# Probabilities and values two steps behind the scores in masked cross attention and self attention

**Trace summary.** One profiled execution on the slowest core, in us unless ns is written; L12 is line 12 of the kernel. 1 busy time (PEld: TensorE's weight loads), 2 busy tenths in 40 slices (PEclk: granted clock), 3 DMA queues, 4 the chain that ended last, 5 costly groups with the idle time before them and its releaser, 6 DMA issues. The chain is left out here.

```text
span 4596.0 us, 84099 instructions
## 1 busy us (share of the span) xinstructions
PE 3283.8 (71%) x23496; PEld 1968.5 (43%) x23496; DVE 3412.2 (74%) x12803; ACT 2302.7 (50%) x4265; POOL 1386.8 (30%) x1134
## 2 busy tenths in 40 slices
PE   4777769998999699997877678866666666622154
PEld 1222224444777344444655455544444444421143
DVE  6999976665788565666888677778889888843358
ACT  5999983333666344443444355545555555500020
POOL 5777760001000222222100222221111111177750
PEclk9999999998999899998999899955555555555575
DMA  2000004000000000000000000000000000020026
GB/s 65 4 4 4 4 20 204 0 0 6 7 7 7 21 1 0 0 0 12 10 10 10 10 1 0 0 10 3 3 3 3 3 3 3 2 108 6 1 84 194
DMA packets 110376, 95.81 MB, mean 21 GB/s; under 512 B 64780, under 2 KB 95704, under 8 KB 107005
## 3 DMA queue, kind: packets, MB, share of 16 engines
q1 hardware_dynamic: 86654, 78.97, 6.0%
q0 software_dynamic: 14336, 10.87, 0.8%
q10 hardware_dynamic: 9216, 4.20, 0.3%
HBM read 55.57 MB, written 57.97 MB: 25 GB/s over the span
## 5 line engine op out<-in xcount | busy, mean ns | idle before, releaser
L394 PE MATMUL PS<-IDENT,a_T 128*77 128x128 f32 (+1 forms) x3584 | 638.2, 320 | 133.1 <-ACT a_Pr L524 111.9
L394 PEld LDWEIGHTS PS<-IDENT,a_T 128*77 128x77 f32 (+1 forms) x3584 | 497.4, 175 | 236.9 <-ACT a_Pr L524 117.0
L976 ACT ACTIVATE l_H<-l_H 128x2048 f32<-128x2048 f32 (+2 forms) x256 | 597.2, 2709 | 2.9 <-POOL l_H L1028 2.7
L1028 POOL TENSOR_TENSOR l_H<-l_feat,l_text 128x4096 f32<-128x4096 f32 x64 | 450.4, 7039 | 131.1 <-PE PS L932 130.5
L932 PE MATMUL PS<-l_H,l_wide 128*32 128x512 f32 (+1 forms) x2560 | 330.1, 591 | 165.7 <-ACT l_H L976 165.6
L1050 DVE TENSOR_TENSOR l_H<-PS,l_text 128x2048 f32<-128x2048 f32 (+1 forms) x192 | 411.9, 2147 | 2.1 <-ACT l_text L1003 2.1
L526 ACT ACTIVATE a_Pr<-PS 77x512 f32<-77x512 f32 (+1 forms) x640 | 374.7, 586 | 75.1 <-PE PS L394 72.6
L608 POOL TENSOR_TENSOR a_T<-a_mx,a_T 128x616 f32<-128x616 f32 x128 | 155.5, 1215 | 788.2 <-DVE a_mx L656 788.2
L596 POOL TENSOR_TENSOR X<-X,a_bo 128x128 f32 (+1 forms) x192 | 106.2, 554 | 766.6 <-ACT a_y L491 766.6
L409 PE MATMUL PS<-a_Pr,a_vaug 77*32 77x128 f32 (+1 forms) x7168 | 310.3, 318 | 20.2 <-issue 16.3
L424 PE MATMUL PS<-IDENT,a_O 128*128 128x128 f32 x256 | 89.3, 349 | 279.1 <-DVE a_O L641 279.1
(11 more groups left out here) (290 smaller groups left out, 8155.5 us busy)
## 6 DMA issues: line engine op xcount, KB each, us to landing
expert_shares<-e_zero SPq DMA_DIRECT2D x16, 1024.0 KB, 22.0
e3c_four<-expert_shares SPq DMA_DIRECT2D x64, 256.0 KB, 3.2
e3x_xin<-expert_rows SPq DMA_DIRECT2D x32, 200.0 KB, 2.5
expert_rows<-e_zero SPq DMA_DIRECT2D x6, 1024.0 KB, 8.7
a_cT<-in_ctxT SPq DMA_DIRECT2D x128, 38.5 KB, 1.7
X<-in_x SPq DMA_DIRECT2D x8, 512.0 KB, 7.3
e_w<-in_L_ffn_w SPq DMA_DIRECT2D x1, 4096.0 KB, 13.6
expert_rows<-e3r_row,e3r_rows_at POOLq DMA_INDIRECT x256, 2.1
```

Of the source, the lines that this page charges most:

```text
L394: last = pe.transpose(PS[0:keys, 4 + g % 2, j * S:(j + 1) * S], T[:, u, c:c + keys], m.IDENT[:, :])
L976: act.activation(cells, cells, ACT.Tanh).then_inc(q[f"tanh{part}"], 1)
L1028: pool.tensor_tensor(H[:, a, lo * S:hi * S].rearrange("p (t f) -> p t f", f=S), bcast(feat[:, a, :], 1, hi - lo), bcast(text[:, a, lo:hi], ...
```

**Starting point.**

| what | value |
|---|---|
| time, median of 3 runs | 4598.51 us (4586.74 to 4618.19) |
| profiled execution: its time / its span | 4597.95 us / 4596.0 us |
| busy: TensorE, VectorE, ScalarE, GpSimd | 71%, 74%, 50%, 30% of the span |
| masked cross attention, first to last masking (L665) | 2115.5 to 2610.7 us |
| self attention, first to last normalised copy (L507) | 2634.3 to 2992.6 us |
| granted TensorE clock, 2300 to 2680 us / 2700 to 3010 us | 0.89 / 0.99 of full speed |

**Reference program.**

```python
def _L2_xattn_ref(query, key, value, mask, Wq, bq, Wk, bk, Wv, bv, Wo, bo):
    ...
    scores = jnp.einsum('bhqd,bhkd->bhqk', q, k) / jnp.sqrt(jnp.float32(DEPTH))
    scores = scores + mask * jnp.float32(-1000000000.0)
    weights = jax.nn.softmax(scores, axis=-1)
    ctx = jnp.einsum('bhqk,bhkd->bhqd', weights, v)
    ctx = ctx.transpose(0, 2, 1, 3).reshape(query.shape[0], -1, D_MODEL)
    return ctx @ Wo.T + bo

def _L2_ffn_ref(x, router_prob, norm_w, norm_b, q_w, q_b, k_w, k_b, v_w, v_b, o_w, o_b):
    ...
    attn = jnp.einsum('bhqd,bhkd->bhqk', q, k) * scale
    attn = jax.nn.softmax(attn, axis=-1)
    attn_out = jnp.einsum('bhqk,bhkd->bhqd', attn, v)
    ...
```

**Patch.**

`lag` becomes 2 in the masked cross attention (`mask`) and in the self attention (`inner`). All else follows from it: which tile is transposed, exponentiated, weighed, turned and projected in a step, the waits that are counted with `lag`, and one more step at the end of each of the two stages. Numbers of slots stay as they are.

```diff
-    lag = 2 if topk else 1
+    lag = 2 if topk or inner is not None or mask is not None else 1
     slots = 4
```

**Predicted.** The prediction took VectorE to set the pace of both stages and summed 4598.5 + 80 (masked stage) + 18 (self attention) + 5 (draining) to about 4702 us, 8 times in 10 between 4660 and 4765 us.

**Effect.** The edit cost 3.6% of the run time.

The changed kernel takes 4768.26 us (median, 4760.67 to 4772.24) against 4599.38 us before: ratio 1.0358, 95% interval 1.034 to 1.0376. The profiled execution has a span of 4765.4 us, 169.4 us more than before.

What follows compares the result with a forecast made beforehand.

Steps and rivals of the forecast that it cites:

- the sum: Both stages: 4598.5 + 80 (masked stage) + 18 (self attention) + 5 (one more draining step each) = about 4702 us.
- the added wait on the two slots: Masked and self attention: before overwriting T of tile s-2, VectorE must see its transposes; about 1.1 and 0.5 us later.
- The rival gain: Masked stage: two-step distance hides uneven ScalarE-TensorE waits, 1 us a step, to about 4535 us; faster by over 1%: 0.06.
- The term that was too small: Masked stage: VectorE's masking waits for transposes of tile s-2, taken as 1.25 us x 64 = 80 us.
- upper case: Masked stage: TensorE idles more and might get the lower clock, making each of these waits longer: near 4765 us.
- The smaller terms: Self attention's added wait, 0.29 us x 64 = 18 us, and one more draining step in each stage, 5 us together.
- the old wait before the reciprocal: Self attention: VectorE's present wait of 0.28 us, said to absorb about half of the 0.5 us delay of its maximum.
- The draining steps: End of the masked and self attention stages: one more draining step in each, put at 5 us together.

**Why it became slower, and where the sum was short.**

**The main cause.** The kernel became 3.6% slower because a second step of distance used up the slack of T's two slots. T holds the scores less their row maximum, which VectorE writes and TensorE transposes; the change moved the transposes from one to two steps behind the scores. VectorE writes tile s into the slot of tile s-2, and with two steps of distance the transposes of tile s-2 stand in the same step, behind the scores of tile s. In the masked stage VectorE, which was busy for 414 of 495 us before, waited 116.0 us in 45 steps (470 us of the stage) for those transposes, where it had waited for none. With four slots of T and the same distance the kernel took 4598.48 us, like before (ratio 0.9996, interval 0.9983 to 1.001). With one slot and the old distance it took 4770.4 us, like the changed kernel (4768.26 us). The wait on the slot is thus both enough for the loss and needed for it.

**What the forecast had.** It found that the second step of distance removes no wait, since T was finished about 2 us before the step that reads it began its transposes; with four slots of T, where the distance is all that is left of the change, nothing was gained. It named the added wait on the two slots, and that the second half of a tile would not wait: the trace after shows the second masking without idle time.

**The rival gain.** That two steps of distance might hide uneven waits between ScalarE and TensorE, to about 4535 us, did not show: even with four slots the time stayed at 4598.48 us.

**The term that was too small.** The forecast of 4702 us took 1.25 us a step, 80 us in all, for the masked stage; it measured 2.3 us a step, 144.9 us. The whole came to 4768.26 us, 3 us above the upper end of the stated range (4660 to 4765 us). The step that failed is taking the durations of the path from the trace of before, where the path ran fast in two steps out of three (2.65 us from the output projection to the last transpose, at a granted clock of 1.00). After the change TensorE idled for about 1.7 and then 1.2 us in a step while VectorE caught up, and the stretch behind it, with scores and transposes on the path, was granted 0.57 and took 3.95 us in the steps read. The first eight transposes took 1.5 us or more in 59 of 61 steps, against 19 of 62 before. The forecast kept this as its upper case, near 4765 us, and it is what came.

Filling the idle time with products that nobody reads raised the stage's clock from 0.83 to 0.98 and took 81.9 us out of the stage; 63.0 us of the loss stayed. Since the stage of before had lost some time to slow steps as well (about 12 us, an estimate from its 19 slow groups of transposes), the wait by itself is about 75 us, 1.2 us a step, and the clock that the change lowered about 70 us. The wait at full clock was thus sized about right at 1.1 us; the lower clock was counted with 0.15 us a step, since one of the two steps read had slow transposes (1.92 us), and came to about 1.1 us.

**The smaller terms.** For self attention the forecast took 0.29 us a step, 18 us. Its own figures, 0.51 us of new wait less the 0.28 us that the old wait before the reciprocal gives back, make 0.23 us, or 15 us. Measured were 13.3 us, with a new wait of 0.54 us and the old one gone. The draining steps were put at 5 us; outside the two stages' steps 6.9 + 4.2 + 0.1 = 11.2 us came on top. With one slot of T and no second step of distance these stretches also took 6.6 us more than before, so they are not draining alone; the rest of their cause stays open. That 18 + 5 us is near 13.3 + 11.2 us is luck.

The Trainium skill, in "TensorE: Matmul & The Clock Gate", section "What's actually happening", says that the throttled clock is the default and that activity releases it, with two levels (1.2 and 2.4 GHz). This case's trace agrees: a granted 0.57 over a stretch means that most of it ran at the lower level, the next two stretches were at 1.00, and added activity alone moved the stage from 0.83 to 0.98.

**What to carry to other kernels.**

A deeper distance between producer and consumer can use up the slots of every tile that lives across it. List the tiles that are written in one step and read in a later one, and see for each whether the reader of the slot's old content now stands in the writer's own step, and behind what. Here four slots instead of two removed the wait; by the same counting three would put the reader one step ahead of the writer again, which was not run. A distance helps only where the consumer waits for the producer: read that in the trace first. Here TensorE's waits in the masked stage of before show none for T ahead of the transposes. When a change makes TensorE wait for another engine in each step, price the TensorE work behind that wait at the lower granted clock as well; here that was the case that came.

**What the runs showed of the hardware that was not expected.**

In the step of the changed kernel read above, the granted clock fell in the stretch where TensorE was busy without a break (3.95 us busy of 3.95 us, at 0.57) and stood at 1.00 in the two stretches in which it was about half idle (1.46 of 3.25 us and 1.71 of 3.10 us busy). The lower clock came after the idle time, not in it, so it met exactly the work that VectorE waited for: a mean clock of 0.83 against 0.92 over the stage hides a path at 0.57. Idle time did not bring it each time: early in the stage one step, after 1.40 and 1.21 us of idle time, still had its eight transposes in 1.19 us. With unread products put into TensorE's idle time, seven more products a step, a step went from 10.16 to 8.86 us.
